# Loading and splitting the expert stage's weights at the seam with the output projection

### What does this kernel compute?

```python
x = x + _L1_attn_ref(_layernorm(x), ...)      # ends with  out @ Wo
x = x + _L1_ffn_ref(_layernorm(x), ...)
# _L1_ffn_ref, B=4, S=512, D=O=1024, E=8, R=16:
base = jnp.einsum('bsd,od->bso', x, W_base) + b_base
xf = x.reshape(-1, D)
gate = softmax(xf @ W_gate.T)
thr = sigmoid(xf @ W_thr + b_thr[0]) * 0.125
w = (gate - thr[:, None]) * (gate >= thr[:, None])
w = w / where(sum(w) == 0, 1, sum(w))
h = jnp.einsum('nd,erd->ner', xf, A_w)
moe = jnp.einsum('ner,ne,eor->no', h, w, B_w) * 2.0
return base + moe.reshape(base.shape)
```

### What does the change do?

The raw weight buffers, the first four x tiles, the bias and the threshold get buffers that live through both stages; the projection's own raw weight buffers are eight of the same. In its last turn the projection issues the 17 loads of the expert stage, in four portions behind the load of each x tile, and waits for all of them before it ends. The expert stage loads nothing of this itself. Its first two weight pieces are split by ScalarE and VectorE around the first LayerNorm, and GpSimd's first bias add waits until all weights are split.

```diff
-def output_projection(nc, sem, layer, oT_d, wo, x_in, x_out):
+def output_projection(nc, sem, layer, oT_d, wo, x_in, x_out, ahead, loads):
...
-        wraw = [sb(f"wraw{k}", [P, D]) for k in range(KC)]
+        wraw = ahead["wraw"][N_RAW - KC:]
...
                     sp.dma_start(xres[q % 2][:, :], x_in[ds((j * 4 + q) * P, P), :]).then_inc(x_loaded[q % 2], 16)
+                    if not more:
+                        for dst, src in loads[q::4]:
+                            sp.dma_start(dst, src).then_inc(s["ahead"], 16)
...
+            sp.wait_ge(s["w_lo"], KC)
             turn(TURNS - 1, False)
             for i in range(2):
                 sp.wait_ge(stored[i], DMA0 + 16 * NT // 2)
+            sp.wait_ge(s["ahead"], 16 * len(loads))
...
+@contextmanager
+def expert_inputs(nc, x_in, w_base, w_small, w_b, bias, b_thr):
...
+        ahead = {"wraw": [sb(f"wraw{i}", [P, D]) for i in range(N_RAW)], "x": [sb(f"x{i}", [P, D]) for i in range(4)],
+                 "bias": sb("bias", [P, D]), "thr": sb("thr_b", [P, 1])}
...
+        loads = [(ahead["x"][q][:, :], x_in[q * P:(q + 1) * P, :]) for q in range(4)]
+        loads += [(ahead["bias"][:, :], bias), (ahead["thr"][:, :], b_thr)]
+        loads += [(raw[:, :].rearrange("p (k n) -> p k n", k=n), src) for raw, (src, n) in zip(ahead["wraw"], parts)]
+        yield ahead, loads
...
             for q in range(4):
                 sp.sem_inc(stored[q], DMA0)
-            for q in range(2):
-                load_x(q, q, 0)
-            sp.dma_start(bias_sb[:, :], bias).then_inc(s["small"], 16)
-            sp.dma_start(thr_b[:, :], b_thr).then_inc(s["small"], 16)
-            for i in range(len(W)):
-                load_w(i)
-            for q in range(2, 4):
-                load_x(q, q, 0)
+                sp.sem_inc(x_loaded[q], 16)
...
-            pool.wait_ge(s["small"], 32)
...
             rstd(0, 0)
+            rstd(1, 1)
+            pool.wait_ge(s["w_lo"], N_RAW)
             add_bias(0, 0)
-            rstd(1, 1)
...
+            for i in range(2):
+                weight_hi(i)
             part_hi(0, 0)
-            for i, (_, n, dst) in enumerate(W):
-                act.wait_ge(w_loaded[i], 16)
...
+            for i in range(2, len(W)):
+                weight_hi(i)
...
             statistics(0, 0, 0, 0)
+            weight_lo(0)
             normalise(0, 0, 0)
             statistics(1, 1, 1, 0)
+            weight_lo(1)
             part_lo(0, 0)
             normalise(1, 1, 1)
-            for i, (_, n, dst) in enumerate(W):
+            for i in range(2, len(W)):
+                weight_lo(i)
-            dve.wait_ge(s["small"], 32)
```

More of the change, by code:

```diff
@@ L983, in _ @@
             batches(pe, batch)
-def output_projection(nc, sem, layer, oT_d, wo, x_in, x_out):
+def output_projection(nc, sem, layer, oT_d, wo, x_in, x_out, ahead, loads):
     s = {n: sem(f"o{layer}_{n}") for n in (
-        *(f"wl{k}" for k in range(KC)), "w_hi", "w_lo", "ol0", "ol1", "o_hi", "o_lo", "x0", "x1", "mm", "sum", "st0", "st1")}
+        *(f"wl{k}" for k in range(KC)), "w_hi", "w_lo", "ol0", "ol1", "o_hi", "o_lo", "x0", "x1", "mm", "sum", "st0", "st1", "ahead")}
     w_loaded, o_loaded, x_loaded, stored = ([s[f"wl{k}"] for k in range(KC)], (s["ol0"], s["ol1"]), (s["x0"], s["x1"]),
@@ L1622, with sb, expert_ffn @@
 N_RAW = 2 + KC + 1
-def expert_ffn(nc, sem, x_in, w_base, w_small, w_b, bias, b_thr, x_out):
+@contextmanager
+def expert_inputs(nc, x_in, w_base, w_small, w_b, bias, b_thr):
+    with ExitStack() as ctx:
+        def sb(name, shape):
+            return ctx.enter_context(nc.sbuf_tensor(f"e_{name}", shape, F32))
+        ahead = {"wraw": [sb(f"wraw{i}", [P, D]) for i in range(N_RAW)], "x": [sb(f"x{i}", [P, D]) for i in range(4)],
+                 "bias": sb("bias", [P, D]), "thr": sb("thr_b", [P, 1])}
+        parts = [(w_small[k * P:(k + 4) * P, :].rearrange("(k p) n -> p k n", p=P), 4) for k in (0, 4)]
+        parts += [(w_base[k * P:(k + 1) * P, :].rearrange("p (o n) -> p o n", o=1), 1) for k in range(KC)]
+        parts += [(w_b.rearrange("p (o n) -> p o n", o=1), 1)]
+        loads = [(ahead["x"][q][:, :], x_in[q * P:(q + 1) * P, :]) for q in range(4)]
+        loads += [(ahead["bias"][:, :], bias), (ahead["thr"][:, :], b_thr)]
+        loads += [(raw[:, :].rearrange("p (k n) -> p k n", k=n), src) for raw, (src, n) in zip(ahead["wraw"], parts)]
+        yield ahead, loads
+def expert_ffn(nc, sem, ahead, x_in, x_out):
     s = {n: sem(f"e_{n}") for n in (
-        "const", "small", *(f"w{i}" for i in range(N_RAW)), "w_hi", "w_lo", "x0", "x1", "x2", "x3", "stats", "pow", "z", "zT_ready",
+        "const", "w_hi", "w_lo", "x0", "x1", "x2", "x3", "stats", "pow", "z", "zT_ready",
         "zT_hi", "zT_lo", "ex", "g_in", "g_exp", "hw", "hwT_ready", "hw_hi", "hw_lo", "out", "xb", "done",
@@ L1631, in expert_ffn @@
     x_loaded, stored = [s[f"x{i}"] for i in range(4)], [s[f"st{i}"] for i in range(4)]
-    w_loaded = [s[f"w{i}"] for i in range(N_RAW)]
     ZT0, HL0, DN0, ZR0, DMA0 = 2, 2, 4, 4, 16
@@ L1640, in expert_ffn @@
         nhalf = sb("nhalf", [P, 1])
-        bias_sb = sb("bias", [P, D])
-        thr_b = sb("thr_b", [P, 1])
-        wraw = [sb(f"wraw{i}", [P, D]) for i in range(N_RAW)]
+        wraw, x, bias_sb, thr_b = (ahead[n] for n in ("wraw", "x", "bias", "thr"))
         wbase = [sb(f"wbase_{n}", [P, KC, D], F32R) for n in ("hi", "lo")]
@@ L1646, in expert_ffn @@
         wexp = [sb(f"wexp_{n}", [P, D], F32R) for n in ("hi", "lo")]
-        x = [sb(f"x{i}", [P, D]) for i in range(4)]
         z = sb("z", [P, D])
@@ L1661, in expert_ffn @@
         block = ctx.enter_context(nc.Block())
[L1664 to L1669, removed]
+        W = [(4, [w[:, k:k + 4, :] for w in wsmall]) for k in (0, 4)]
+        W += [(1, [w[:, k:k + 1, :] for w in wbase]) for k in range(KC)]
+        W += [(1, [w[:, :].rearrange("p (o n) -> p o n", o=1) for w in wexp])]
         def turns(eng, turn):
@@ L1682, in load_x @@
                 sp.dma_start(x[q][:, :], x_in[ds(t * P, P), :]).then_inc(x_loaded[q], 16)
-            def load_w(i):
-                src, n, _ = W[i]
-                sp.dma_start(wraw[i][:, :].rearrange("p (k n) -> p k n", k=n), src).then_inc(w_loaded[i], 16)
             for q in range(4):
                 sp.sem_inc(stored[q], DMA0)
-            for q in range(2):
-                load_x(q, q, 0)
-            sp.dma_start(bias_sb[:, :], bias).then_inc(s["small"], 16)
-            sp.dma_start(thr_b[:, :], b_thr).then_inc(s["small"], 16)
-            for i in range(len(W)):
-                load_w(i)
-            for q in range(2, 4):
-                load_x(q, q, 0)
+                sp.sem_inc(x_loaded[q], 16)
             def turn(j, last):
@@ L1748, in part_hi, with weight_hi @@
                                    pz[:, half, :].rearrange("p (k n) -> p k n", n=P), ACT.Copy).then_inc(s["zT_hi"], 1)
+            def weight_hi(i):
+                n, dst = W[i]
+                act.activation(dst[0], wraw[i][:, :].rearrange("p (k n) -> p k n", k=n), ACT.Copy).then_inc(s["w_hi"], 1)
+            for i in range(2):
+                weight_hi(i)
             part_hi(0, 0)
-            for i, (_, n, dst) in enumerate(W):
-                act.wait_ge(w_loaded[i], 16)
-                act.activation(dst[0], wraw[i][:, :].rearrange("p (k n) -> p k n", k=n), ACT.Copy)\
-                    .then_inc(s["w_hi"], 1)
+            for i in range(2, len(W)):
+                weight_hi(i)
             def experts(t, par):
@@ L1847, in finish, with weight_lo @@
                         .then_inc(s["done"], 1)
[L1849 to L1853, removed]
-            for i, (_, n, dst) in enumerate(W):
+            def weight_lo(i):
+                n, dst = W[i]
                 dve.wait_ge(s["w_hi"], i + 1)
@@ L1857, in _ @@
                                   ALU.subtract).then_inc(s["w_lo"], 1)
-            dve.wait_ge(s["small"], 32)
+            statistics(0, 0, 0, 0)
+            weight_lo(0)
+            normalise(0, 0, 0)
+            statistics(1, 1, 1, 0)
+            weight_lo(1)
+            part_lo(0, 0)
+            normalise(1, 1, 1)
+            for i in range(2, len(W)):
+                weight_lo(i)
             def turn(j, last):
@@ L1970, in build @@
         attention(nc, sem, 1, x2, wqkv[1], *rope[1], swaps[1], oT_d[1])
[L1971 to L1974, removed]
+    with expert_inputs(nc, x3, *ffn1) as (ahead, loads):
+        with stage(nc) as sem:
+            output_projection(nc, sem, 1, oT_d[1], wo[1], x2, x3, ahead, loads)
+        with stage(nc) as sem:
+            expert_ffn(nc, sem, ahead, x3, out)
 def rope_tables(pair_of, sign_of):
```

### Where does the old version spend its time?

How to read it: one execution, slowest core, us unless ns; L and a number is a source line. 1 busy time by engine, 2 the same in 40 slices (tenths; PEclk the granted TensorE clock), 3 DMA queues, 4 the chain that set the end, 5 groups by cost and what they waited for, 6 DMA issues and landing times. The chain is left out here.

```text
span 2912.1 us, 50930 instructions
## 1 busy us (share of the span) xinstructions
PE 2608.1 (90%) x15312; PEld 1828.1 (63%) x15312; DVE 1797.7 (62%) x4437; ACT 1095.2 (38%) x2381; POOL 1123.9 (39%) x801
## 2 busy tenths in 40 slices
PE   7999997999998799791969999979999987997999
PEld 6665653765654588681857565537656544876887
DVE  5677775667775433588756777765677753215543
ACT  2345454145555211470622454541354553002000
POOL 7456553546564100000054656545466642002110
PEclk9999998999999999896979999989999998998999
DMA  4323222422321421000244232213232314434111
GB/s 158 110 78 93 84 61 66 140 84 80 98 77 38 168 72 58 1 1 0 98 151 124 74 103 67 82 66 120 80 104 77 93 40 152 147 109 149 71 60 44
DMA packets 121086, 253.05 MB, mean 87 GB/s; under 512 B 12720, under 2 KB 39728, under 8 KB 120880
## 3 DMA queue, kind: packets, MB, share of 16 engines
q1 hardware_dynamic: 120912, 251.03, 27.0%
HBM read 166.57 MB, written 84.41 MB: 86 GB/s over the span
## 5 line engine op out<-in xcount | busy, mean ns | idle before, releaser
L617 ACT ACTIVATE a_prob<-a_pst 128x512 f32<-128x512 f32 (+3 forms) x1536 | 660.6, 493 | 560.4 <-PE a_pst L898 555.1
L710 DVE CUSTOM_DVE_ANT_0 a_psh<-a_psh,a_edge 128x128 f32<-128x128 f32 (+3 forms) x1024 | 479.7, 516 | 193.6 <-PE a_psh L851 172.6
L898 PE MATMUL a_pst<-a_qst,a_kst 128*128 128x512 f32 (+2 forms) x1536 | 487.9, 372 | 24.0 <-DMA a_qst<-rowmax 19.0
L851 PE MATMUL a_psh<-a_kst,a_qst 127*128 127x512 f32 (+3 forms) x1536 | 484.2, 363 | 16.2 <-DVE a_mx L710 6.1
L517 POOL TENSOR_TENSOR a_prob<-a_prob 128x2048 f32<-128x2048 f32 (+1 forms) x96 | 405.6, 4226 | 239.7 <-PE a_ppv L914 239.7
L851 PEld LDWEIGHTS a_psh<-a_kst,a_qst 127*128 127x128 f32 x1536 | 272.0, 189 | 229.8 <-DVE a_mx L713 92.7
L713 DVE TENSOR_REDUCE a_mx<-a_psh 128x1 f32<-128x512 f32 x512 | 329.1, 685 | 124.7 <-PE a_psh L851 123.7
L898 PEld LDWEIGHTS a_pst<-a_qst,a_kst 128*128 128x128 f32 x1536 | 287.5, 194 | 167.1 <-ACT a_prob L617 104.3
L914 PE MATMUL a_ppv<-a_prob,a_vg 128*32 128x512 f32 (+3 forms) x3072 | 319.8, 503 | 0.0
L502 POOL TENSOR_SCALAR_AFFINE_SELECT a_prob<-a_prob 128x512 f32<-128x512 f32 x256 | 161.8, 639 | 192.3 <-ACT a_prob L617 192.2
L927 PE MATMUL a_pden<-a_prob,a_ones 128*32 128x512 f32 (+3 forms) x2304 | 222.5, 479 | 14.1 <-POOL a_prob L517 14.1
(11 more groups left out here) (231 smaller groups left out, 4208.3 us busy)
## 6 DMA issues: line engine op xcount, KB each, us to landing
a_qst<-q SPq DMA_DIRECT2D x192, 256.0 KB, 4.5
a_wraw<-in_wqkv SPq DMA_DIRECT2D x52, 512.0 KB, 4.3
q<-a_stg_hi SPq DMA_DIRECT2D x64, 256.0 KB, 2.1
q<-a_stg_lo SPq DMA_DIRECT2D x64, 256.0 KB, 2.4
a_kst<-kT SPq DMA_DIRECT2D x96, 128.0 KB, 2.5
oT<-a_oT SPq DMA_DIRECT2D x32, 256.0 KB, 2.4
oT<-a_vT SPq DMA_DIRECT2D x32, 256.0 KB, 2.9
h_oraw<-oT SPq DMA_DIRECT2D x16, 512.0 KB, 4.0
```

The lines of the kernel that those rows point to most:

```text
L617: act.activation(prob[k % len(prob)][:, h, off:], pst[:, (k * GH + h) % 3, off:], ACT.Exp, scale=scale).then_inc(s["exp_done"], 1)
L710: part = dve.tensor_tensor_reduce(scores, scores, edge[:, BANK - n:], 1.0, 2 * MASKED, ALU.add, ALU.max, mx_hq[kc][:, h, qt:qt + 1])
L851: mm = pe.matmul(psh[:, at, i * n:(i + 1) * n], qst[par][0:P - 1, h, qt * P:(qt + 1) * P], kst[par][0:P - 1, kc * BANK:kc * BANK + n], sta ...
L898: pe.matmul(pst[:, (k * GH + h) % 3, off:], kst[par][:, ki * P:(ki + 1) * P], qst[par][:, h, qc * BANK + off:(qc + 1) * BANK], start=True, ...
```

### How long did it take before?

| what | value |
|---|---|
| median of 3 runs | 2916.91 us (2914.6 to 2921.62) |
| profiled execution, its own time | 2913.83 us |
| its span | 2912.1 us |
| TensorE busy, share of the span | 2608.1 us, 90% |
| VectorE busy | 1797.7 us, 62% |
| granted TensorE clock, mean | 0.952 |
| projection's last sum on VectorE (L1087) starts | 2618.84 us |
| expert stage, from one tile's L1924 to the next | 16.4 us |
| TensorE busy, 2622 to 2632 us, granted clock | 0.00 of 10 us, 0.50 |
| TensorE busy, 2636 to 2642 us, granted clock | 0.10 of 6 us, 0.50 |
| TensorE busy, 2660 to 2676 us, granted clock | 16.00 of 16 us, 1.00 |

### Did it help?

New time over old: 0.9971, so close to no change.

The changed kernel takes 2908.60 us (median, 2905.32 to 2911.05) against 2916.91 us (2914.49 to 2921.62) of the kernel before: ratio 0.9971, 95% interval 0.9963 to 0.9980. The forecast was 2908.0 us.

The account below looks back on a forecast made before the run. VectorE's sequence at the seam was taken to bound the start of tile 0's last products, with a fixed TensorE-bound tail after. Gains of 3.6, 3.6 and 2.2 us, less 0.4, gave minus 9.0 us: 2908 us, range 2903.5 to 2913.

Parts of the forecast that it names:

- VectorE's own sequence, not TensorE, sets tile 0's last products: At the seam between projection and expert stage, TensorE has almost nothing to do until VectorE has split the first weights.
- The statistics start earlier: At the expert stage's start, x and weights are already there, so VectorE's statistics start at 2623.4, not 2627.01: minus 3.6 us.
- The idle time before z, filled by a split: Before z, GpSimd's power follows the statistics at once and a 1.15 us weight split covers it: minus 3.6 us.
- the collision of the bias add with the small splits: Two small-weight splits took 4.51 us beside GpSimd's bias add; with adds after the weights they should cost 2.3: minus 2.2 us.
- Not the 8 MB moved: At the seam, what brings VectorE to tile 0's last products counts, not the 8 MB moved; no size of its own.
- Given back: On GpSimd, two bias adds of 2.4 to 3.3 us each stand ahead of tile 2's reciprocal root: 0.4 us taken off.
- the ways to the other side: Adds collide with tile 0's gating, delaying tile 2's root up to 6.5 us; loads delay projection: within 0.3%, chance 0.48.
- The loads disturb nothing in the projection's last turn: In the last projection turn, the early loads have time to land and TensorE never waits for x; no cost counted.
- The 40 us that the loads were given: In the last projection turn, the early loads were said to have some 40 us to land.
- The clock rises earlier and is off this path: At the seam, TensorE's half-speed clock (0.50) rises earlier but does not affect the path; no gain counted.
- The first term: At the expert stage's start, VectorE's statistics begin earlier because x and weights are already there: minus 3.6 us.

### Why was the prediction right, and where it was not?

The main cause of the 8.3 us is that x, bias, threshold and weights are already on the core when the expert stage starts. With the early loads alone, in the old order of work, the kernel was 5.6 us faster than before by the medians (ratio 0.9977, 0.9967 to 0.9986), and the stretch from the projection's last sum to tile 0's last products fell from 41.14 to 34.68 us. All of the change brought it to 32.78 us. With GpSimd's new order alone, and the loads in their old place, it was still 39.75 us.

- That VectorE's own sequence, not TensorE, sets tile 0's last products: right. In all the kernels with early loads these products started 8.0 or 9.0 us after the last weight split, wherever that ended, and the rest of the kernel took 251.8 to 251.9 us.
- The statistics start earlier, forecast minus 3.6 us: measured 8.17 - 4.65 = 3.52 us, counted from the projection's last sum.
- The idle time before z, filled by a split, forecast minus 3.6 us, and the collision of the bias add with the small splits, forecast minus 2.2 us: together 5.8 forecast, and the stretch from the statistics to the last split's end fell by 24.96 - 19.17 = 5.79 us. It is made up a little otherwise, so that the sum fits so closely is in part luck. The root, one element in each of 128 partitions, took 1.45 us beside a split instead of 0.55, so 0.44 us of idle time stayed (minus 3.15). The two small splits took 2.3 instead of 4.4 us (minus 2.15). And the second split filled a wait for transposes that the sum had left out (minus 0.48).
- "Not the 8 MB moved" is the step that is wrong as it was put. In the old trace the transfers hid behind VectorE, but only because VectorE was late. With the loads left where they were and only GpSimd's order changed, ScalarE waited for each weight piece, the splits came every 1.28 us instead of 1.14, and the kernel took 2912.78 against 2913.88 us, no difference beyond the spread; the stretch was 39.75 us. VectorE's part of it, from the statistics to the last split's end, fell by 2.92 us without the early loads and by 5.79 with them. The 2.92 us are the idle time before z, for which GpSimd's order was enough; the gain from the missing collision went into the waits for the weights.
- Given back, forecast 0.4 us for tile 2's root behind the two bias adds: this term was mis-sized, and its mechanism was another. The root was in time: it ended at 2650.71 us, and VectorE started tile 2's z at 2653.20. The 0.95 us (8.96 against 8.01) is one 128x8 subtraction of the gating chain, which took 1.25 us instead of 0.29 and ended 0.03 us after GpSimd's two adds. With the adds held back behind the gating it took 0.29 us again, and the stretch fell to 31.83 us. The forecast had the collision with the gating among the ways to the other side, not in the sum; it came, at 0.95 us and not at up to 6.5. The Trainium skill, page "SBUF — State Buffer", section "Who interferes with whom", says that VectorE and GpSimd contend only for a port pair that they share, and that this is an exclusive lock. By that section a VectorE instruction with two SBUF inputs contends with a GpSimd instruction that reads SBUF, `tensor_scalar` can contend in its 2-port modes, and in these the one that issues first holds the pair for the whole instruction. The traces agree: of the two small splits in the old kernel the one ahead of the add took 1.22 us and the one behind it 3.37, the root took 1.45 us beside a split that had started first, and the 128x8 operation waited out the add.
- The loads disturb nothing in the projection's last turn: right, with 43.52 us for the turn in both. VectorE waited 6.6 of its 43.9 us there for x and the rest for TensorE, before all 43.9 for TensorE, and one sum started some 0.5 us late without further effect. The 40 us that the loads were given hold for the first of them only: the last were issued some 19 us before the stage opened, which was enough.
- The clock rises earlier and is off this path: right here. From 2636 to 2642 us the granted clock was 0.88, before 0.50, and TensorE still waited 2.58 us for the gating. It isn't so in general: with the loads left in place the clock fell during such a wait and held back tile 0's last products by 0.63 us.

The sum was 9.4 - 0.4 = 9.0 us; measured 9.31 - 0.95 = 8.36 us, and 0.27 in the rest of the kernel. The first term and the one given back both erred to the side of too large a gain, and the unforeseen 0.27 us hid part of it. That the median came out 0.6 us from the forecast is luck beyond this: the interval of the measured gain is 5.8 to 10.8 us. Why the rest of the kernel is 0.27 us shorter in all kernels with early loads stays open; more than half of it is a gain of 0.013 us a tile.

### What carries over to other kernels?

Loads that look hidden behind a slow engine may be hidden only until that engine is mended; ask for each piece when it arrives and when the mended engine will want it, and move the loads and the order of work together. Where VectorE is the path, look at what GpSimd does beside it, down to the smallest operation: two adds moved out of the way of the splits (1.9 us gained net) held up a 128x8 operation for 0.96 us, and a place behind the chain cost nothing. And for a change of some us in a long kernel, measure the stretch that it touches: here its parts agreed within 0.02 us between kernels that share them, while the nearly untouched part ahead of it spread by 7.6 us.

### What did the runs show of the hardware?

- A VectorE operation of 8 elements a partition took 1.25 us instead of 0.29 when it started amid a 128x1024 add of 2.37 us on GpSimd, and ended 0.03 us after it (1.27 and 1.32 us in the two other kernels with such adds there); its neighbours, reductions, a reciprocal and 128x1 operations of 0.14 to 0.17 us, kept their times beside the same adds. So did the statistics (1.29 us).
- Of a 128x1024 fp32 subtraction on VectorE and a 128x1024 fp32 add on GpSimd, the later one was held: a split behind the add took 3.37 us instead of 1.22, and that add, which itself came 0.16 us after a split, 3.26 instead of 2.37.
- TensorE's granted clock fell from 1.00 to 0.50 (2.4 to 1.2 GHz) after the engine had done nothing for 2.70 us, behind several us of dense work at 1.00; the next six products of 512 columns came 0.43 us apart instead of 0.23. In the changed kernel it stayed at 1.00 through a gap of 2.58 us in the same place, and here nothing was lost. So a pause of this size may or may not cost the clock; the runs don't show what decides.
